# Attention values on TensorE: exponentials as the stationary operand, quotients in SBUF, outputs transposed through a scores bank

**Trace summary.** The page is one execution under the profiler, slowest core; times in us unless marked ns, Lnnn a source line. Parts: engine busy times, 40 slices in busy tenths (PEclk is TensorE's granted clock), DMA queues, the critical chain, the costliest instruction groups (busy, mean ns, idle before and its releaser), DMA issues.

```text
span 1957.9 us, 39136 instructions; the slowest of 8 cores (1937.0 to 1957.9 us)
## 1 busy us (share of the span) xinstructions
PE 1867.3 (95%) x13728; PEld 842.9 (43%) x13728; DVE 969.2 (50%) x1415; ACT 455.2 (23%) x499; POOL 647.2 (33%) x641
## 2 busy tenths in 40 slices
PE   2899989999989999999999999999999999999997
PEld 1455434444434444444444444444444444444443
DVE  4787232332424013212566667667667666666642
ACT  2566100000001000000332333333333333333320
POOL 1111100000000000101444545655665665665654
PEclk9899999999999999999999999999999999999998
DMA  8687767749898334312444545546455555655553
GB/s 178 173 225 212 141 158 192 207 139 226 277 279 291 109 113 145 69 27 47 95 127 107 138 114 133 148 130 142 135 149 130 159 159 138 171 157 131 173 166 129
DMA packets 195630, 300.39 MB, mean 153 GB/s; under 512 B 76914, under 2 KB 117234, under 8 KB 184178
## 3 DMA queue, kind: packets, MB, share of 16 engines
q1 hardware_dynamic: 141696, 238.27, 39.4%
q0 software_dynamic: 13328, 33.84, 12.4%
q10 hardware_dynamic: 40418, 25.79, 4.6%
HBM read 251.68 MB, written 88.35 MB: 174 GB/s over the span
## 4 chain that ended last, share of the span: by engine, by line
PE 84%; DMA 7%; DVE 4%; ACT 2%; issue 2%; POOL 0%; ACTq 0%; SPq 0%; DVEq 0%; POOLq 0%
PE pd L721 39%; PE ps L663 21%; PE ps L685 10%; PE ps L746 4%; PE pa L793 3%; PE ps L643 3%; PE ps L773 3%; ACT xns L1089 2%; DVE stats L826 2%; DMA vd<-stg 2%; DMA rawl<-qt 1%; DMA kd<-stg 1%; PE ps L757 1%; DMA wraw<-wq 1%; DMA xt<-xin 1%
## 5 line engine op out<-in xcount | busy, mean ns | idle before, releaser
L721 PE MATMUL pd<-ffw,xnT 128*128 128x512 fp8e4 x3584 | 838.7, 380 | 0.4 <-DVE tt L1022 0.4
L721 PEld LDWEIGHTS pd<-ffw,xnT 128*128 128x128 bf16 x3584 | 317.4, 97 | 333.8 <-issue 5.3
L997 DVE TENSOR_REDUCE mx<-ps 128x8 bf16<-128x1024 f32 x256 | 313.3, 1224 | 291.8 <-PE ps L746 291.3
L663 PE MATMUL ps<-ring,xnT 128*128 128x512 bf16 x2048 | 446.4, 381 | 11.1 <-DVE stg L851 10.1
L1128 ACT ACTIVATE et<-ps 128x1024 bf16<-128x1024 f32 x256 | 262.2, 1024 | 646.3 <-PE ps L773 642.5
L663 PEld LDWEIGHTS ps<-ring,xnT 128*128 128x128 bf16 x2048 | 200.9, 98 | 256.3 <-issue 17.6
L1276 POOL TENSOR_TENSOR qbd<-qst,mask 128x512 bf16<-128x512 bf16 x128 | 133.4, 1043 | 291.5 <-PE ps L773 288.6
L685 PE MATMUL ps<-xnT,ring 128*128 128x512 bf16 x1024 | 222.1, 379 | 6.1 <-ACT stg L1115 6.0
L851 DVE TENSOR_TENSOR stg<-ps,bias 128x512 bf16<-128x512 f32 x64 | 44.0, 691 | 336.5 <-PE ps L663 304.2
L1297 POOL TENSOR_TENSOR xr<-xr,tt 128x512 f32<-128x512 f32 x112 | 156.5, 1398 | 54.5 <-DVE tt L1022 44.2
L1276 POOL TENSOR_TENSOR kbd<-kst,mask 128x512 bf16<-128x512 bf16 x128 | 135.5, 1059 | 86.7 <-PE ps L746 78.5
(11 more groups left out here) (74 smaller groups left out, 1257.8 us busy)
## 6 DMA issues: line engine op xcount, KB each, us to landing
wraw<-wq SPq DMA_DIRECT2D x64, 1024.0 KB, 7.0
xt<-xin SPq DMA_DIRECT2D x64, 512.0 KB, 8.4
xr<-xin SPq DMA_DIRECT2D x112, 256.0 KB, 3.3
out<-xr SPq DMA_DIRECT2D x112, 256.0 KB, 2.2
fy<-out SPq DMA_DIRECT2D x70, 256.0 KB, 4.6
out<-fy SPq DMA_DIRECT2D x70, 256.0 KB, 3.5
od<-avs ACTq DMA_DIRECT2D x512, 18.0 KB
ods<-od SPq DMA_DIRECT2D x16, 576.0 KB, 4.5
```

Of the source, the lines that this page charges most:

```text
L663: ins = e.matmul(ps[:, mm * 512:(mm + 1) * 512], xnT[:, k, m * 128:(m + 1) * 128], ring[:, (oo + 4) % 6 * 8 + kk, :], start=(k == 0), stop ...
L721: ins = e.matmul(pd[u % 3][:, :], xnT[:, k, m * 128:(m + 1) * 128], ffw[:, hb % 3, c % 4, q * 512:(q + 1) * 512].bitcast(FP8), start=(c == ...
L997: e.reduce_max(dst, ps[:, hh * 1024:(hh + 1) * 1024].rearrange("p (j i e) -> p j i e", j=2, i=4), axis=AX.X).then_inc(s_mx, 1)
```

**Timings so far.**

| | before |
|---|---|
| time, median of 2 runs | 1953.99 us (1952.93 to 1955.06) |
| the profiled execution: its own time, its span | 1959.46 us, 1957.9 us |
| TensorE (PE) busy, share of the span | 95% |
| VectorE (DVE), ScalarE (ACT), GpSimd (POOL) busy | 50%, 23%, 33% |
| chain that ended last: PE, DMA, DVE, ACT | 84%, 7%, 4%, 2% |
| of it dense (L721), values (L793) | 39%, 3% |
| PE busy in 1000-1200, 1200-1400, 1400-1600, 1600-1800 us | 196.50, 199.28, 199.04, 199.26 of 200 us each |
| DVE busy in the same stretches | 129.30, 132.43, 130.61, 130.85 us |
| granted TensorE clock in the same stretches | 0.99, 1.00, 1.00, 1.00 |

**Computes.**

```python
xn = layernorm(x)                                   # [tokens, 4096]
q = einsum('bse,edh->bsdh', xn, Wq)                 # d = 128, h = 32 heads
k, v = einsum('bse,edh->bsdh', xn, Wk), einsum('bse,edh->bsdh', xn, Wv)   # 8 heads
k, v = repeat(k, 4, axis=-1), repeat(v, 4, axis=-1) # each head of k and v for 4 of q
scores = einsum('bsdh,bseh->bsde', q, k) / sqrt(128)
attn = softmax(scores, axis=-1)                     # over e, for each token and d
out = einsum('bsde,bseh->bsdh', attn, v)            # per token: [128 d] x [8 heads]
W = int4_dequantize(qweight) * scales + zeros       # [4096, 4096]
y = x + out.reshape(..., 4096) + xn @ W.T + 2 * (xn @ lora_A.T) @ lora_B.T
```

**Modification.** The values matmul has its operands exchanged: a token's 128 x 128 exponentials are stationary and its 9 value columns move, so the result has d on partitions and 9 numbers for each token. ScalarE copies out 128 x 144 instead of 128 x 512, and nothing is written to `od`. VectorE divides each group from SBUF into a block's `ogt`. Once in a block TensorE turns the 8 heads of `ogt` (128 x 128 each) into one scores bank, and ScalarE copies them to `og`, whose columns are now ordered by head and then d. The next transposed scores in that bank wait for this copy. The additions on GpSimd and the loads of `ogl` follow the new order of columns: a load of `ogl` reads 8 pieces of 32 bytes from a row instead of one of 256 bytes. The copy of a group stands ahead of the exponentials in ScalarE's order, and the steps of reciprocal and multiplication leave the VectorE schedule, in which the unpacking of weights (`split`) moves into other slots.

```diff
-                for j in (2 * hh, 2 * hh + 1):
-                    for i in range(4):
-                        t = 4 * j + i
-                        ins = e.matmul(pa[32 * i:32 * i + 9, j * 128:(j + 1) * 128],
-                                       vt[:, m % 2, :, (g % 8) * 16 + t],
-                                       et[:, t * 128:(t + 1) * 128],
-                                       start=True, stop=True, skip_group_check=True)
+                for t in range(8 * hh, 8 * hh + 8):
+                    ins = e.matmul(pa[:, 9 * t:9 * t + 9], et[:, t * 128:(t + 1) * 128],
+                                   vt[:, m % 2, :, (g % 8) * 16 + t],
+                                   start=True, stop=True, skip_group_check=True)
                 ins.then_inc(s_av, 1)
+            def out_turn(m):
+                e.wait_ge(s_nm, 8 * m + 8)
+                e.wait_ge(s_mx, min(16 * m + 19, NH))
+                for h in range(8):
+                    ins = e.transpose(pog[:, 128 * h:128 * h + 128],
+                                      ogt[:, m % 2, h, :], ident)
+                ins.then_inc(s_ot, 1)
...
# scores_t
+                if H >= 18 and H % 16 == 2:
+                    e.wait_ge(s_og, H // 16)
...
# VectorE: attn_recip and attn_out (one reciprocal, four multiplications for a block) go
+            def normalize(g):
+                r = avs[:, g % 2, :]
+                e.wait_ge(s_ev, g + 1)
+                if g >= 1:
+                    e.wait_ge(s_nm, g)
+                e.reciprocal(rc, r[:, 8:144:9]).then_inc(s_rc, 1)
+                if g % 8 == 0 and g >= 16:
+                    e.wait_ge(s_ot, g // 8 - 1)
+                e.wait_ge(s_rc, g + 1)
+                t0 = (g % 8) * 16
+                e.tensor_tensor(ogt[:, (g // 8) % 2, :, t0:t0 + 16].rearrange("p h t -> p t h"),
+                                r.rearrange("p (t h) -> p t h", h=9)[:, :, 0:8],
+                                rc.unsqueeze(2).broadcast_to([128, 16, 8]),
+                                ALU.mult).then_inc(s_nm, 1)
...
# ScalarE
-                e.activation(avs, pa[:, :], AF.Identity).then_inc(s_ev, 1)
-                e.wait_ge(s_ev, g + 1)
-                rows = od[g * 16:(g + 1) * 16, :].rearrange(
-                    "(j i) (h d) -> i h j d", i=4, h=9)
-                for i in range(4):
-                    e.dma_start(out=rows[i],
-                                in_=avs[32 * i:32 * i + 9, :].rearrange("h (j d) -> h j d", j=4)
-                                ).then_inc(s_as, 16)
+                if g >= 2:
+                    e.wait_ge(s_nm, g - 1)
+                e.activation(avs[:, g % 2, :], pa[:, 0:144], AF.Identity).then_inc(s_ev, 1)
+            def out_rows_evict(m):
+                e.wait_ge(s_ot, m + 1)
...
+                e.activation(og, pog, AF.Identity).then_inc(s_og, 1)
...
# SyncE, the loads of ogl
-                    e.dma_start(out=ogl[:, i % 2, :],
-                                in_=ogd[m * 128:(m + 1) * 128, nb * 128:(nb + 1) * 128]
+                    e.dma_start(out=ogl[:, i % 2, :].rearrange("p (h d) -> p h d", h=8),
+                                in_=ogd[m * 128:(m + 1) * 128, :].rearrange(
+                                    "p (h d) -> p h d", h=8)[:, :, nb * 16:(nb + 1) * 16]
                                 ).then_inc(s_ogl[i % 2], 16)
```

More of the change, by code:

```diff
@@ L126 @@
         STEPS[_p + _c - 4] = [("split", 8 * _nb + _c, h) for h in range(2)]
[L127 to L130, removed]
 for _nb in range(2, FNB):
@@ L137 @@
 STEP_AT = {long_slot(p): v for p, v in STEPS.items()}
-OUT_AT = {v[1:]: s for s, l in STEP_AT.items() for v in l if v[0] == "out"}
-RECIP_OF = {s: v[1] for s, l in STEP_AT.items() for v in l if v[0] == "recip"}
-OUT_OF = {s: m for (m, i), s in OUT_AT.items() if i == 3}
+OG_TURN = {S0 + HP * (16 * m + 18) + AT_MT: m for m in range(MT)}
+OG_AT = [S0 + HP * (16 * m + 18) + AT_MT + 7 for m in range(MT)]
+OUT_OF = {s: m for m, s in enumerate(OG_AT)}
 SPLIT_AT = {v[1]: s for s, l in sorted(STEP_AT.items()) for v in l if v[0] == "split"}
 def og_slot(m):
-    return OUT_AT[m, 3]
+    return OG_AT[m]
 def direct(u):
@@ L166 @@
 LAST = [u for u in range(MT - 1, NU, MT) if not direct(u)]
-LAST_AT = {OUT_AT[MT - 1, i // 2] + 3 + 5 * (i % 2): u for i, u in enumerate(LAST)}
+LAST_AT = {OG_AT[MT - 1] + 3 + 5 * i: u for i, u in enumerate(LAST)}
 FIX_LOAD = {}
@@ L171 @@
 for _u in FIXUP:
-    _o = OUT_AT[_u % MT, _u // MT // 2]
+    _o = OG_AT[_u % MT]
     _s = max(_o - 14, low_slot(_u) + 27)
@@ L218, in build_program @@
     bd = nc.dram_tensor("bd", [1, 2048], BF16, kind="Internal").ap()
-    od = nc.dram_tensor("od", [TOKC, 1152], F32, kind="Internal").ap()
     ogd = nc.dram_tensor("ogd", [TOKC, 1024], BF16, kind="Internal").ap()
@@ L261, in build_program @@
         et = sb("et", [128, 2048], BF16, TB + 11776)
-        avs = sb("avs", [128, 512], F32, TB + 15872)
-        ods = sb("ods", [128, 9, 128], F32, TB + 17920)
+        rc = sb("rc", [128, 16], F32, TB + 15872)
+        avs = sb("avs", [128, 2, 144], F32, TB + 16000)
+        ogt = sb("ogt", [128, 2, 8, 128], BF16, TB + 17920)
         og = sb("og", [128, 1024], BF16, TB + 22528)
@@ L293, in build_program @@
         ps = psum("ps", [128, 2048], F32)
+        pog = ps[:, 512:1024].bitcast(BF16)
         pt = [pd[0][:].bitcast(BF16), pd[1][:].bitcast(BF16), pd[2][:].bitcast(BF16),
@@ L364, in build_program @@
         s_ev = sem("ev")
-        s_as = sem("as")
-        s_od = sem("od")
+        s_rc = sem("rc")
+        s_nm = sem("nm")
+        s_ot = sem("ot")
         s_og = sem("og")
@@ L518, in sp_prog @@
                     v_load(m)
[L519 to L525, removed]
                 if s - 6 in OUT_OF:
                     m = OUT_OF[s - 6]
-                    e.wait_ge(s_og, 5 * (m + 1))
+                    e.wait_ge(s_og, m + 1)
                     e.dma_start(out=ogd[m * 128:(m + 1) * 128, :], in_=og).then_inc(s_ogs, 16)
@@ L783, in values @@
                     e.wait_ge(s_v[m % 2], 32 * (m // 2 + 1))
[L784 to L789, removed]
-                for j in (2 * hh, 2 * hh + 1):
-                    for i in range(4):
-                        t = 4 * j + i
-                        ins = e.matmul(pa[32 * i:32 * i + 9, j * 128:(j + 1) * 128],
-                                       vt[:, m % 2, :, (g % 8) * 16 + t],
-                                       et[:, t * 128:(t + 1) * 128],
-                                       start=True, stop=True, skip_group_check=True)
-                ins.then_inc(s_av, 1)
+                if H == 0:
+                    e.wait_ge(s_ones, 1)
+                elif hh == 0:
+                    e.wait_ge(s_ev, g)
+                for t in range(8 * hh, 8 * hh + 8):
+                    ins = e.matmul(pa[:, 9 * t:9 * t + 9], et[:, t * 128:(t + 1) * 128],
+                                   vt[:, m % 2, :, (g % 8) * 16 + t],
+                                   start=True, stop=True, skip_group_check=True)
+                ins.then_inc(s_av, 1)
+            def out_turn(m):
[5 more added lines that the diff above has]
+                ins.then_inc(s_ot, 1)
             for s in range(DENSE + TAIL):
@@ L810, in pe_prog @@
                     turn_max(H)
+                if s in OG_TURN:
+                    out_turn(OG_TURN[s])
                 for u in LOW_AT.get(s, ()):
@@ L963, in dve_prog @@
             e.wait_ge(s_ta, 2 * MT)
-            e.memset(pa[:, :], 0.0).then_inc(s_zero, 1)
-            e.wait_ge(s_zero, 2)
             i = 0
@@ L1050, in dve_prog @@
                     max_rows(H)
+                g = hit(s, S0 + 3 * HP + AT_MT + 1, 2 * HP, NG)
+                if g is not None:
+                    normalize(g)
                 for u in SCALE_AT.get(s, ()):
@@ L1055, in dve_prog @@
                 for what, n, *part in STEP_AT.get(s, ()):
[L1056 to L1061, removed]
+                    split(n, *part)
         def act_prog(e):
@@ L1133, in evict_av @@
                 e.wait_ge(s_av, 2 * g + 2)
-                if g >= 1:
-                    e.wait_ge(s_as, 64 * g)
-                e.activation(avs, pa[:, :], AF.Identity).then_inc(s_ev, 1)
-                e.wait_ge(s_ev, g + 1)
-                rows = od[g * 16:(g + 1) * 16, :].rearrange(
-                    "(j i) (h d) -> i h j d", i=4, h=9)
-                for i in range(4):
-                    e.dma_start(out=rows[i],
-                                in_=avs[32 * i:32 * i + 9, :].rearrange("h (j d) -> h j d", j=4)
-                                ).then_inc(s_as, 16)
+                if g >= 2:
[3 more added lines that the diff above has]
+                e.wait_ge(s_ot, m + 1)
+                if m >= 1:
+                    e.wait_ge(s_ogs, 16 * m)
+                    n_fix = sum(1 for u in FIXUP if u % MT <= m - 1)
+                    if n_fix:
+                        e.wait_ge(s_fx, n_fix)
+                e.activation(og, pog, AF.Identity).then_inc(s_og, 1)
```

(32 more changed lines are left out.)

**Forecast.** TensorE was taken as the bound. 1954 us plus 8 for values steps and 8 for turns made 1970, VectorE's 3 us loss about offset by `pa`; 1966 was taken, as the way in may vanish, 8 in 10 between 1936 and 1998.

**After the run.** The kernel now needs 0.59% more time.

| | before | after |
|---|---|---|
| time, median | 1957.03 us (10 runs) | 1968.24 us (11 runs) |
| ratio to before, 95% interval | | 1.0059 [1.0042, 1.0076] |
| the profiled execution: its time, its span | 1959.46, 1957.9 us | 1968.88, 1967.0 us |
| PE, DVE, ACT, POOL busy, us | 1867.3, 969.2, 455.2, 647.2 | 1871.1, 1040.2, 445.8, 670.7 |
| first to last values step, median of 8 cores | 971.7 us | 983.3 us |

The kernel is 0.6% slower, 8 to 15 us by the interval.

A forecast was written before the change was run, and what follows sets the result against it.

The forecast's parts named there:

- the three terms: Values steps 8 us longer, turns 8 us more, VectorE's small operations losing 3 us, about what `pa`'s earlier release gives back.
- The bound is TensorE's order of starts in the 256 values steps: TensorE, busy 199 of every 200 us, was taken as the bound; the distance between its starts there counts.
- The values step gets 0.03 us longer: On TensorE, the step was to go from 0.37 to 0.40 us, 8 us over 256 steps.
- the 0.11 us way in: Time on TensorE between seven dense matmuls and the values matmuls before the change; some was expected to stay.
- The 40 ns: Price for each values matmul with its weight load, from eight matmuls on `sel` that take 0.32 us.
- The forecast's strongest other way: Weight loads under 30 ns, no 0.11 us: step 0.24 us, 33 us less, kernel about 1929 us; no separate chance given.
- The turns: Eight transposes on TensorE in each of 16 blocks, about 57 ns each: 0.5 us a block, 8 us.
- VectorE's small operations lose 3 us: 128 pairs of small operations in VectorE's unpacking slots make row maxima late and stop TensorE: an estimated 3 us.
- the earlier release of `pa`: Gain expected from freeing that bank sooner, about equal to the 3 us lost through VectorE.

**Why the prediction was right, and where its sum was not.**

The time, 1968.24 us, is close to the 1966 us forecast, and the direction was right: a loss of 11.2 us by the medians, 0.6%, where 12 us was forecast. But two of the three terms were wrong, by about 19 and 13 us in opposite directions, and their errors cancelled. That the total came so close was luck.

- *The bound is TensorE's order of starts in the 256 values steps* (a step is the work from the values matmuls of one half group to those of the next). This held. The loss lies between the first and the last values step (971.7 us before, 983.3 us after, medians of 8 cores). Nothing was forecast for the end after the last values step: it grew by 0.6 us (60.6 to 61.2 us), as the last turn lies there.
- *The values step gets 0.03 us longer, 8 us in all, at 40 ns for a matmul behind its own 128-column weight load, with part of the 0.11 us way in (what passes between the dense matmuls and the first values matmul) kept.* This step failed. The step became 0.044 us shorter, 11.2 us in all. Each load with its 9-column matmul takes 27 ns: with every values matmul doubled, eight more took 0.21 us. The way in from the dense matmuls (those of the quantized product) vanished: they start 0.216 us apart in the traces, where the forecast took 0.213 us, so the way in was 0.09 us before and not 0.11 us, and after the change the values start when the dense matmuls are through. From the first values matmul to the scores, 0.08 us that does not depend on the number of matmuls stands beside the eight times 27 ns. The 40 ns were taken from the matmuls on `sel`, which use 32 rows of the array each and move 128 columns: they were no measure for the loads. The forecast's strongest other way, under 30 ns for each load and no way in, is what happened, but its price, a step of 0.24 us and 33 us gained, left out the 0.08 us and had 0.11 us for the way in; and it did not have what eats the gain up elsewhere.
- The Trainium skill, "TensorE: Matmul & The Clock Gate", section "Back-to-back issue gap", has about 60 cycles (a floor of about 25 ns) as the isolated gap between matmuls of 1 to 64 columns, and says that at few columns this leaves out the weight loads. The 27 ns here, at a granted clock of 1.00, are near that floor with a 128 x 128 load before every matmul.
- *The turns* (the 8 heads of a block, transposed on TensorE) *cost 0.5 us a block, 8 us.* Nearly right: 0.63 us, 9.5 us over the 15 blocks in the stretch. With one transpose instead of eight a block cost 0.23 us: 0.39 us for seven transposes, as forecast at 57 ns each, and 0.19 us of a way in that the sum did not have.
- *VectorE's small operations lose 3 us, which the earlier release of `pa` (the bank of the values' results) gives back.* This step failed, in size. TensorE's wait for the row maxima of the scores, which VectorE computes, grew from 2.4 to 13.1 us (medians of 8 cores), and a wait costs about 0.15 us more than its idle time; the wait for `pa` that went was 2.4 us on the slowest core, 1.7 us on one and 1.2 us or less on the six others. The operations are not small: the division (the multiplication of 128 elements by the reciprocals) takes 0.73 us, more than the old multiplication of 256 (median 0.59 us), and with its reciprocal, 0.25 us, it stands at times ahead of two unpacking operations (0.7 to 0.9 us each), after which the next row maximum is late. Written head by head the division took 0.38 us, the wait fell to 10.0 us, and the kernel's ratio to before went from 1.0059 to 1.0030. With a small copy in place of reciprocal and division the wait was 6.4 us and the ratio 1.0026. The unpacking put back into its old slots changed nothing that shows (1.0055).
- The Trainium skill, "SBUF — State Buffer", in the note on cachelines in the section "Door 1: The DMA port swizzle", says that an access which crosses to a new 16-byte line pays a penalty. The division whose writes jump 256 bytes took 0.73 us, and 0.38 us with the writes side by side and the reads jumping 36 bytes: the direction agrees for the writes, but reads and writes were changed together.

The main cause of the outcome: the exchange of the operands itself gained 11.2 us, and what it needs around it lost more. The turns took 9.5 us, and about 13 us went into irregular steps, by the waits and their count nearly all of it late row maxima (an estimate); putting a small copy in place of VectorE's reciprocal and division gave most of that back (10.9 us in the traced stretch, 6.5 us by the times). The sum is -11.2 + 9.5 + 13.3 = 11.6 us, where the last term is what remains of the measured stretch. The time is that of the slowest core: in the two traced executions its stretch was 10.6 us shorter but began 3.3 us later, so the time fell by 7.4 us there; that the medians differ from the stretch for the same reason is not shown. The rest of the late maxima goes in part with the shorter step, which leaves VectorE less time: with every values matmul doubled, and the step 0.215 us longer, the wait fell from 13.1 to 8.3 us.

**What to carry to other kernels.**

An exchange of operands is priced at the way in and out of the group as well as at each matmul: a trace row of another group, which moves more columns, can mislead, as the 40 ns did for the 27 ns here. An engine that is half idle can still end the wait that counts: look at what stands in one row ahead of the operation that the bound engine waits for, and how long each really takes with the strides it has. And two errors of over 10 us can add up to a good forecast: check the terms, not the total.

**What the runs showed of the hardware that was not expected.**

- Matmuls of 9 columns, each with its own 128 x 128 bf16 weights, started 27 ns apart (eight and sixteen in a row), at a granted clock of 1.00, though the record of one load is 96 ns long.
- The way from dense matmuls into matmuls on four column groups of 9 columns took 0.09 us; into full-array ones nothing that shows (dense matmuls start 0.216 us apart).
- One division on VectorE (a multiplication by reciprocals) of 128 elements took 0.73 us written with jumps of 256 bytes and 0.38 us written in runs of 16 elements. Single ones took up to 2.03 and 1.61 us; what holds those was not looked into.
- The next operation on VectorE does not wait for the end of such a record: an unpacking started 0.35 us after the start of a division of 0.73 us, and 0.30 us after that of one of 0.38 us, but the first took 0.90 us and the second 0.68 us.
- A wait of TensorE for a row maximum with 0.35 us of idle time in the trace made its step 0.50 us longer.
